# A graph network on 50,000 nodes: the last node tile covers 384 rows in place of 512

**Trace summary.** The page is one execution under the profiler, slowest core; times in us unless marked ns, Lnnn a source line. Parts: engine busy times, 40 slices in busy tenths (PEclk is TensorE's granted clock), DMA queues, the critical chain, the costliest instruction groups (busy, mean ns, idle before and its releaser), DMA issues.

```text
span 3110.3 us, 53920 instructions
## 1 busy us (share of the span) xinstructions
PE 3048.8 (98%) x14381; PEld 2530.0 (81%) x14381; DVE 2140.7 (69%) x4545; ACT 2137.9 (69%) x3820; POOL 1496.7 (48%) x1294
## 2 busy tenths in 40 slices
PE   5999999999999999999999999999999999998998
PEld 4788888888888888888888888888888888886997
DVE  6666666666666666666666666666666666657887
ACT  5777777777777777777777777777777777763443
POOL 5344444444444444444444444444444443325776
PEclk9999999999999999999999999999999999998999
DMA  4345444544454445544554455444544454438886
GB/s 132 100 123 145 125 129 131 144 132 125 128 144 135 126 125 142 140 123 126 139 141 128 126 134 144 128 129 128 144 134 123 119 133 125 109 85 271 261 262 192
DMA packets 455783, 437.76 MB, mean 141 GB/s; under 512 B 38826, under 2 KB 337344, under 8 KB 455706
## 3 DMA queue, kind: packets, MB, share of 16 engines
q1 hardware_dynamic: 415536, 358.69, 41.3%
q0 software_dynamic: 38304, 76.32, 9.9%
q10 hardware_dynamic: 1866, 1.89, 0.2%
HBM read 213.43 MB, written 224.10 MB: 141 GB/s over the span
## 4 chain that ended last, share of the span: by engine, by line
PE 92%; DMA 2%; issue 2%; POOL 2%; DVE 1%; SPq 0%; ACT 0%; DVEq 0%; ACTq 0%; POOLq 0%
PE bank L1821 34%; PE bank L1807 34%; PE bank L1710 11%; PE bank L1832 9%; PE bank L667 1%; PE bank L1840 1%; DMA z_out<-z_table,from_all 1%; PE bank L657 1%; POOL out L518 1%; POOL z_out L503 1%; DMA out<-x_res,out_all 1%; PE bank L1745 0%; DMA nat_i<-in_src 0%; SPq L418 0%; DMA z_table<-z_out 0%
## 5 line engine op out<-in xcount | busy, mean ns | idle before, releaser
L917 POOL TENSOR_TENSOR h_lo<-h,h_hi 128x512 fp32r<-128x512 f32 x392 | 508.3, 1297 | 1400.9 <-ACT h_hi L1172 1400.9
L1807 PE MATMUL bank<-a_hi,w_hi 128*128 128x512 f32 x1568 | 613.7, 391 | 4.4 <-DVE h L1520 4.2
L1807 PE MATMUL bank<-a_hi,w_lo 128*128 128x512 f32 x1568 | 617.7, 394 | 0.0
L1821 PE MATMUL bank<-h_hi,w_lo 128*128 128x512 f32 x1568 | 616.7, 393 | 0.0
L1807 PE MATMUL bank<-a_lo,w_hi 128*128 128x512 f32 x1568 | 613.8, 391 | 0.0
L1821 PE MATMUL bank<-h_lo,w_hi 128*128 128x512 f32 x1568 | 612.7, 391 | 0.0
L1821 PE MATMUL bank<-h_hi,w_hi 128*128 128x512 f32 x1568 | 611.4, 390 | 0.0
L1167 ACT ACTIVATE ex<-ex 128x512 f32<-128x512 f32 x392 | 247.8, 632 | 332.5 <-DVE ex L1513 332.5
L1172 ACT ACTIVATE h_hi<-h 128x512 fp32r<-128x512 f32 x392 | 248.0, 633 | 298.9 <-DVE h L1520 298.9
L1520 DVE SCALAR_TENSOR_TENSOR h<-ex,bank 128x512 f32<-128x512 f32 x392 | 268.9, 686 | 207.4 <-ACT ex L1167 206.4
L1513 DVE TENSOR_SCALAR ex<-bank 128x512 f32<-128x512 f32 x392 | 269.8, 688 | 162.9 <-ACT bank L1162 162.8
(11 more groups left out here) (226 smaller groups left out, 5704.2 us busy)
## 6 DMA issues: line engine op xcount, KB each, us to landing
z_table<-z_out SPq DMA_DIRECT2D x390, 256.0 KB, 4.2
own_table<-own SPq DMA_DIRECT2D x96, 320.0 KB, 2.2
x_in<-in_x SPq DMA_DIRECT2D x98, 256.0 KB, 4.5
x_res<-in_x SPq DMA_DIRECT2D x98, 256.0 KB, 4.1
out<-x_res SPq DMA_DIRECT2D x98, 256.0 KB, 2.1
z_out<-own_table SPq DMA_DIRECT2D x98, 256.0 KB
agg_in<-agg_table SPq DMA_DIRECT2D x95, 256.0 KB, 3.8
hT_table<-h SPq DMA_DIRECT2D x380, 64.0 KB
```

The source lines that it names most:

```text
L917: pool.tensor_tensor(h2_lo[:, q, c, :], h2[:, c % 2, :], h2_hi[:, q, c, :].bitcast(F32), ALU.subtract)\
L1807: last = pe.matmul(Y[c % 2][:, :], W[2][a][:, k * H + c * P:k * H + (c + 1) * P], A1[b][:, q, k, :], start=(k == 0 and m == 0), stop=(k == ...
L1821: last = pe.matmul(ZB(n, c)[:, :], W[3][a][:, k * H + c * P:k * H + (c + 1) * P], H2[b][:, q, k, :], start=(k == 0 and m == 0), stop=(k == ...
```

**Old kernel.**

| what | value |
|---|---|
| time, median of 3 runs (lowest to highest) | 3112.05 us (3111.72 to 3114.04) |
| the profiled execution's own time | 3112.24 us |
| its span | 3110.3 us |
| granted clock, mean | 0.995 |
| TensorE (PE) busy | 3048.8 us (98%) |
| VectorE, ScalarE busy | 2140.7, 2137.9 us (69% each) |
| GpSimd busy | 1496.7 us (48%) |
| chain that ended last, share by engine | PE 92%, DMA 2%, issue 2%, POOL 2%, DVE 1% |

**Task.**

```python
def _gin_agg(x, edge_index):
    src, dst = (edge_index[0], edge_index[1])
    return x + jax.ops.segment_sum(x[src], dst, num_segments=N)

edge_index = jnp.stack([src, dst])
h = jnp.maximum(_layernorm(x, axis=-1), 0.0)
# inside the network, on h:
h = _gin_agg(h, edge_index)
h = jnp.maximum(h @ w1 + b1, 0.0) @ w2 + b2
h = jax.nn.elu(h)
h2 = _gin_agg(h, edge_index)
out = jnp.maximum(h2 @ w3 + b3, 0.0) @ w4 + b4
x = x + out
```

**Change tried.** For the tile n = T - 1 alone, the number of blocks of 128 rows becomes 3, and every slice, load, store and rearrangement of that tile follows; the tile begins at row 50,000 - 384. All other tiles keep 512 rows. The turned rows go through HBM in pieces of 32 x 3 values in place of 32 x 4. The diff's core (all other sites get the same `cols(n)` or `subs(n)`):

```diff
         def permuted(columns):
-            return columns.rearrange("p (a j c) -> p j a c", a=4, j=SUB)
+            return columns.rearrange("p (a j c) -> p j a c", a=4, c=Q)
...
+        def subs(n):
+            return -(-(N - (T - 1) * ROWS) // P) if isinstance(n, int) and n == T - 1 else SUB
+        def cols(n):
+            return slice(0, subs(n) * P)
...
         def node_rows(table, n):
-            base = N - ROWS if isinstance(n, int) and n == T - 1 else n * ROWS
-            return table[bass.ds(base, ROWS), :].rearrange("(p j) f -> p (j f)", j=SUB)
+            base = N - subs(n) * P if isinstance(n, int) and n == T - 1 else n * ROWS
+            return table[bass.ds(base, subs(n) * P), :].rearrange("(p j) f -> p (j f)", j=subs(n))
...
             for f in parts:
-                rows = z_table[bass.ds(base, ROWS), f * P:(f + 1) * P]
-                engine.dma_start(rows.rearrange("(g b j) c -> b j g c", b=Q, j=SUB),
-                                 z_out[f * Q:(f + 1) * Q, q, :].rearrange("b (j g c) -> b j g c", j=SUB, g=4))\
+                rows = z_table[bass.ds(base, subs(n) * P), f * P:(f + 1) * P]
+                engine.dma_start(rows.rearrange("(g b j) c -> b j g c", b=Q, j=subs(n)),
+                                 z_out[f * Q:(f + 1) * Q, q, 0:subs(n) * H].rearrange("b (j g c) -> b j g c", j=subs(n), g=4))\
...
             def store_h(n, q):
+                width = Q * subs(n)
                 for a in range(4):
-                    sp.dma_start(rows[:, :, a * P:(a + 1) * P],
-                                 h0[a * Q:(a + 1) * Q, q, :].rearrange("i (b c) -> i b c", b=4))\
+                    sp.dma_start(rows[:, :, a * width:(a + 1) * width],
+                                 h0[a * Q:(a + 1) * Q, q, cols(n)].rearrange("i (b c) -> i b c", b=4))\
...
             def upper_2(n, c, q):
-                act.activation(h2_hi[:, q, c, :], h2[:, c % 2, :], ACT.Copy).then_inc(h2_hi_ready, 1)
+                act.activation(h2_hi[:, q, c, cols(n)], h2[:, c % 2, cols(n)], ACT.Copy).then_inc(h2_hi_ready, 1)
...
-                        last = pe.matmul(ZB(n, c)[:, :], W[3][a][:, k * H + c * P:k * H + (c + 1) * P], H2[b][:, q, k, :],
+                        last = pe.matmul(ZB(n, c)[:, cols(n)], W[3][a][:, k * H + c * P:k * H + (c + 1) * P], H2[b][:, q, k, cols(n)],
```

More of the change, by code:

```diff
@@ L275, in permuted @@
         def permuted(columns):
-            return columns.rearrange("p (a j c) -> p j a c", a=4, j=SUB)
+            return columns.rearrange("p (a j c) -> p j a c", a=4, c=Q)
         def by_row(columns):
-            return columns.rearrange("p (j a c) -> p j a c", a=4, j=SUB)
+            return columns.rearrange("p (j a c) -> p j a c", a=4, c=Q)
+        def subs(n):
+            return -(-(N - (T - 1) * ROWS) // P) if isinstance(n, int) and n == T - 1 else SUB
+        def cols(n):
+            return slice(0, subs(n) * P)
         def apart(engine):
@@ L725, in load_x @@
                 wait(sp, h0_ready, n - 1)
-                sp.dma_start(x_in[:, q, :], node_rows(x, n)).then_inc(x_loaded[q], 16)
+                sp.dma_start(x_in[:, q, cols(n)], node_rows(x, n)).then_inc(x_loaded[q], 16)
             def load_agg(n, q):
@@ L736, in load_agg @@
                     sp.wait_ge(scattered[1 - odd], 8 * E0)
-                sp.dma_start(agg_in[:, q, :], node_rows(agg_table, n)).then_inc(agg_loaded[q], 16)
+                sp.dma_start(agg_in[:, q, cols(n)], node_rows(agg_table, n)).then_inc(agg_loaded[q], 16)
             def store_h(n, q):
@@ L752, in load_hT @@
                 sp.wait_ge(hT_stored[q], 4 * filled(n, q))
-                sp.dma_start(hT[:, :], hT_table[q * P:(q + 1) * P, :]).then_inc(hT_loaded[q], 16)
+                sp.dma_start(hT[:, cols(n)], hT_table[q * P:(q + 1) * P, cols(n)]).then_inc(hT_loaded[q], 16)
             def store_z(n, q, parts=range(4)):
@@ L762, in load_res @@
                 wait(sp, out_stored[q], filled(n, q) - 16)
-                sp.dma_start(x_res[:, q, :], node_rows(x, n)).then_inc(res_loaded[q], 16)
+                sp.dma_start(x_res[:, q, cols(n)], node_rows(x, n)).then_inc(res_loaded[q], 16)
             def store_out(n, q):
@@ L768, in store_out @@
                     sp.wait_ge(out_stored[1 - q], filled(T - 2, 1 - q))
-                sp.dma_start(node_rows(out, n), x_res[:, q, :]).then_inc(out_stored[q], 16)
+                sp.dma_start(node_rows(out, n), x_res[:, q, cols(n)]).then_inc(out_stored[q], 16)
             def own_store(e, q):
@@ L911, in node_add @@
                 pool.wait_ge(agg_loaded[q], filled(n, q))
-                pool.tensor_tensor(agg_in[:, q, :], agg_in[:, q, :], h0[:, q, :], ALU.add).then_inc(h1_ready, 1)
+                pool.tensor_tensor(agg_in[:, q, cols(n)], agg_in[:, q, cols(n)], h0[:, q, cols(n)], ALU.add).then_inc(h1_ready, 1)
             def low_h2(n, c, q):
                 pool.wait_ge(h2_hi_ready, KC * n + c + 1)
-                pool.tensor_tensor(h2_lo[:, q, c, :], h2[:, c % 2, :], h2_hi[:, q, c, :].bitcast(F32), ALU.subtract)\
+                pool.tensor_tensor(h2_lo[:, q, c, cols(n)], h2[:, c % 2, cols(n)], h2_hi[:, q, c, cols(n)].bitcast(F32), ALU.subtract)\
                     .then_inc(h2_lo_ready, 1)
@@ L1139, in norm @@
                 wait(act, hT_stored[q], 4 * filled(n, q) - 64)
-                for j in (2 * half, 2 * half + 1):
+                for j in range(2 * half, min(2 * half + 2, subs(n))):
                     last = act.activation(h0[:, q, j * D:(j + 1) * D], x_in[:, q, j * D:(j + 1) * D], ACT.Relu,
@@ L1148, in upper_hT @@
                 wait(act, l1_ps, KC * (n - 1))
-                act.activation(by_row(hT_hi[:, q, :]), permuted(hT[:, :]), ACT.Copy).then_inc(hT_hi_ready, 1)
+                act.activation(by_row(hT_hi[:, q, cols(n)]), permuted(hT[:, cols(n)]), ACT.Copy).then_inc(hT_hi_ready, 1)
             def relu_1(n, c):
                 act.wait_ge(l1_ps, KC * n + c + 1)
-                act.activation(L1B(n, c)[:, :], L1B(n, c)[:, :], ACT.Relu, bias=b1_col[:, c:c + 1]).then_inc(r1_ready, 1)
+                act.activation(L1B(n, c)[:, cols(n)], L1B(n, c)[:, cols(n)], ACT.Relu, bias=b1_col[:, c:c + 1]).then_inc(r1_ready, 1)
             def upper_1(n, c, q):
@@ L1157, in upper_1 @@
                 wait(act, l2_ps, KC * (n - 1))
-                act.activation(a1_hi[:, q, c, :], L1B(n, c)[:, :], ACT.Copy).then_inc(a1_hi_ready, 1)
+                act.activation(a1_hi[:, q, c, cols(n)], L1B(n, c)[:, cols(n)], ACT.Copy).then_inc(a1_hi_ready, 1)
             def bias_2(n, c):
                 act.wait_ge(l2_ps, KC * n + c + 1)
-                act.activation(Y[c % 2][:, :], Y[c % 2][:, :], ACT.Identity, bias=b2_col[:, c:c + 1])\
+                act.activation(Y[c % 2][:, cols(n)], Y[c % 2][:, cols(n)], ACT.Identity, bias=b2_col[:, c:c + 1])\
                    .then_inc(pre2_ready, 1)
@@ L1166, in exp_2 @@
                 act.wait_ge(min2_ready, KC * n + c + 1)
-                act.activation(ex2[:, c % 2, :], ex2[:, c % 2, :], ACT.Exp).then_inc(ex2_ready, 1)
+                act.activation(ex2[:, c % 2, cols(n)], ex2[:, c % 2, cols(n)], ACT.Exp).then_inc(ex2_ready, 1)
             def upper_2(n, c, q):
@@ L1171, in upper_2 @@
                 wait(act, z_ps, SUB * (n - 1))
-                act.activation(h2_hi[:, q, c, :], h2[:, c % 2, :], ACT.Copy).then_inc(h2_hi_ready, 1)
+                act.activation(h2_hi[:, q, c, cols(n)], h2[:, c % 2, cols(n)], ACT.Copy).then_inc(h2_hi_ready, 1)
             def relu_3(n, k):
                 act.wait_ge(z_flipped, KC * n + k + 1)
-                act.activation(ZB(n, k)[:, :], ZB(n, k)[:, :], ACT.Relu, bias=b3_col[:, k:k + 1]).then_inc(r3_ready, 1)
+                act.activation(ZB(n, k)[:, cols(n)], ZB(n, k)[:, cols(n)], ACT.Relu, bias=b3_col[:, k:k + 1]).then_inc(r3_ready, 1)
             def upper_3(n, k):
@@ L1180, in upper_3 @@
                 wait(act, l4_ps, KC * n + k - 1)
-                act.activation(a3_hi[:, k % 2, :], ZB(n, k)[:, :], ACT.Copy).then_inc(a3_hi_ready, 1)
+                act.activation(a3_hi[:, k % 2, cols(n)], ZB(n, k)[:, cols(n)], ACT.Copy).then_inc(a3_hi_ready, 1)
             def bias_4(n):
@@ L1185, in bias_4 @@
                 wait(act, o_ps, n)
-                act.activation(oT[:, :], OB[:, :], ACT.Identity, bias=b4_col[:, 0:1]).then_inc(oT_ready, 1)
+                act.activation(oT[:, cols(n)], OB[:, cols(n)], ACT.Identity, bias=b4_col[:, 0:1]).then_inc(oT_ready, 1)
             act.wait_ge(pool_const, 16)
@@ L1471, in norm @@
                 dve.wait_ge(x_loaded[q], filled(n, q))
-                for j in range(SUB):
+                for j in range(subs(n)):
                     last = dve.bn_stats(bn[:, j, :], x_in[:, q, j * D:(j + 1) * D])
@@ L1494, in flip_h @@
                 dve.wait_ge(h1_ready, n + 1)
-                dve.transpose(h0[:, q, :].rearrange("p (b j a) -> p b j a", b=4, j=SUB),
```

(27 more changed lines are left out.)

**After the run.** Run time stayed within half a per cent, down by 0.21%.

The changed kernel takes 3105.98 us (median of 16 runs, 3103.99 to 3108.26), beside 3111.98 us (median of 16 runs, 3110.67 to 3114.04) for the kernel before: 6.0 us less. The ratio is 0.9979 with a 95% interval of 0.9972 to 0.9986, that is 4.4 to 8.7 us. The kernel is faster beyond doubt; whether it is by more than 0.2% (6.2 us) the interval leaves open.

What follows compares the result with a forecast made beforehand. The prediction took TensorE to set the time in the last tile, with the z store and the tail's first gather behind it. Savings of 5.9 + 0.15 + 0.8, about 6.9 us, gave 3105.2 us, between 3102.8 and 3108.2.

Steps and rivals of the forecast that it cites:

- the sum of 6.85 us: Whole forecast gain: 5.9 us for TensorE's matmuls, 0.15 for the last turning of z, 0.8 for its store.
- the pace of a matmul: Last tile's layers 1 to 3: 108 matmuls at 0.172 us each save 6.2 us, or 5.7 with a fixed part.
- weight loads: Last tile's matmuls: loading weights, about 0.11 us each at 128 columns, stays well below 0.17 us and doesn't bind.
- The elementwise chain keeps up: Last tile, layer 2's result: the chain of some 4.8 us shortens by about 1 us, TensorE's lead work by only 0.5.
- The last turning of z: Last tile, ahead of the z store: this 0.72 us step loses about 0.15 us.
- The store of z: End of the last tile: the 6.22 us store moves a quarter less, part is latency, saving 0.3 to 1.2 us.
- layer 4: Last tile: it lies behind the z store and should be worth nothing.
- the smaller pieces of the turned rows: Last tile: these pieces lie a step ahead of their use and cost nothing.
- The rest of the tail only shifts: Tail behind the z store and first gather: it moves earlier, with no gain or loss of its own.
- The rival: Tail's first gathers hang on something unmoved, the gain becomes a wait, about 3112 us; chance of within 0.2% was 0.29.
- The chance of 0.68: Whole kernel: the chance given to being faster by more than 0.2%, which is 6.2 us.

**Why the prediction was right.**

The prediction was 3105.2 us, between 3102.8 and 3108.2; measured are 3105.98 us. Its gain of about 6.9 us against a measured 6.0 (interval 4.4 to 8.7) is right in size, and the stages of the profile bear out its sum. From a landmark that the change leaves alone (an earlier tile's transposes, some 35 us before the last tile's layer 2) to the first gather of the tail, the changed kernel takes 7.0 us less in each of two pairs of profiles.

The main cause is TensorE's columns. The last tile's layers 1 to 3 are 108 matmuls on an engine that had nothing to wait for, and each now begins 0.174 us after the one before in place of 0.229. With these matmuls alone cut to 384 columns, and all loads, elementwise steps and stores left at 512 rows, the store of z began 5.66 us earlier; with the matmuls alone put back to 512 columns, it began 0.14 us earlier than before, and the kernel's time went back to 3110.97 us beside 3112.59.

That the sum of 6.85 us came so close to these 7.0 us is in part luck: a wait that it left out and a store that it counted too low nearly cancel. Point by point:

- The prediction took the pace of a matmul to go by its columns, for 5.7 to 6.2 us, with 5.9 in the sum. The starts are 0.229, 0.174 and 0.118 us apart at 512, 384 and 256 columns, 0.055 for each 128. So 108 x 0.055 = 5.9 us: right. What is left at no columns is about 7 ns a matmul (an estimate: 0.229 less four times 0.0555), where the prediction allowed for none to 15. That weight loads wouldn't bind was right too, down to 256 columns. The Trainium skill ("TensorE: Matmul & The Clock Gate", Back-to-back issue gap) gives columns / 2.4 + 2.5 ns for an isolated matmul, an estimate of 162 ns for 384 columns, and 131 ns a matmul for 512 columns in a sustained stream. This kernel's 174 ns is 7% above the first, and its 229 ns at 512 columns contradicts the second, so the measurement decides.
- "The elementwise chain keeps up" was checked for one chain only, from layer 2 to the last operand of layer 3, and that one did keep up. Another was overlooked: the second chunk of the last tile's layer 3 takes the bank of the previous tile's last chunk, which is turned, activated and split first. Before, these steps were done 0.47 us ahead of TensorE. They still have 512 columns, and TensorE now comes 0.66 us sooner (12 x 0.055): a wait of 0.25 us that was not there before, and 0.36 us until TensorE is back at its pace. Both ends of that lead stood in the trace of the kernel before. In the changed kernel the store of z begins 5.80 us sooner, 5.66 of it by the matmuls with this wait and 0.14 by the shorter turning of z.
- The last turning of z was put at 0.15 us and measured 0.14. The store of z was put at 0.3 to 1.2 us, with 0.8 in the sum, and fell from 6.22 to 5.04 us (6.25 to 4.96 in the second pair): 1.2 to 1.3 us, at the upper end and 0.4 above the term. With only the store put back to 512 rows it took 6.36 us again and the first gather came 1.4 us later. How much of the store is latency, as the prediction had it, the runs leave open: a quarter of the bytes gave a fifth of the time in the first pair, but stores of one size range from 6.22 to 6.90 us at 512 rows and from 4.81 to 6.14 at 384.
- That layer 4 and the smaller pieces of the turned rows are worth nothing fits: the matmuls of layers 1 to 3, the turning and the store account for the 7.0 us, and between landmark and layer 2 the changed kernel gained 0.68 us, which is its 12 matmuls of layer 1.
- "The rest of the tail only shifts" holds within what a run scatters: 290.0 to 292.3 us from the first gather to the end in eight profiles, with no order by what was changed. The rival, a tail that hangs on something that doesn't move, did not occur: the first gather came 3.4 to 3.8 us behind the end of the last tile's z store in every kernel.
- The 1.0 us between the 7.0 us of the stages and the 6.0 us of the medians was not traced to a cause. The start of the kernel, up to the landmark, varied by 2.2 us in eight profiles and the tail by 2.3 us, and the interval of the ratio holds both numbers. The chance of 0.68 was for a gain of more than 0.2%; 0.21% was measured, and on which side of that border the median fell is luck.

**What to carry to other kernels.**

Where one engine is busy without a gap, a ragged last tile is worth cutting to its rows, and its worth is the number of that engine's instructions on the path times the difference in pace, read from rows of two widths. Then ask which other chains were just quick enough before: here a bank that is read for the tile before, and next the queue that issues the stores. When only one tile shrinks, its neighbours keep their old length and become the wait: with the last tile's matmuls at 256 columns only 3.1 of another 6 us came through to the first gather.

**What the runs showed of the hardware.**

The granted clock at the start differs from run to run of the same kernel. In two profiles each of the two kernels, TensorE idled 2.3 us up to about 84 us. In the 8 us behind that the mean clock was 1.00 in one profile and 0.79 in the other of either kernel; at 0.79 a part ran at the lower level, 1.2 GHz (0.50 from 84 to 86 us in one, from 86 to 88 us in the other). The same idle time came before both outcomes. From the end of it to the first turning of results took 35.77 us in both profiles at 1.00, and 36.80 and 36.98 us in those at 0.79. A change worth a few us can look a us better or worse by this alone. The Trainium skill ("TensorE: Matmul & The Clock Gate", Part 1) says that the number of matmuls that run at the low clock at a kernel's start varies between runs of one kernel; these profiles show such a variation later in a kernel, where two of four had no fall at all.

Issuing costs a queue time that isn't steady. SyncE's four issues of the previous tile's z store took 3.81 us together in the kernel before, the changed one and the one with matmuls of 256 columns; in the last of these they took 0.60, 0.63, 1.01 and 1.44 us, one after the other. The two issues of the last tile's store on that queue took 1.26 us in the changed kernel and 2.77 us with 256 columns, where they also began 1.0 us after the half on ScalarE's queue. What makes an issue longer no run here shows.
